# First cross attention of a two-layer perceiver block: the value bias moved behind the softmax, and the score loop written two steps at a time

## The chip, the cores and the metric

One NeuronCore of a Trainium2 chip runs the whole program. The metric is the device time of one execution in microseconds (us); the kernel before was run three times, with a median of 615.28 us (614.71 to 615.48).

## The reference, cut to what matters

`x` is (2, 128, 128), the context `ctx_1024` is (2, 2048, 128). Two layers follow each other; each is a cross attention into the context, an attention and a feed-forward part, each added to `x`. The change touches only the first cross attention of layer 0 (16 heads of 8 dimensions):

```
qh, kh, vh = proj(ln(x), Wq, bq), proj(ctx, Wk, bk), proj(ctx, Wv, bv)   # y = x @ W.T + b, split in 16 heads
scores = einsum('bhqd,bhkd->bhqk', qh, kh) / sqrt(8)
attn   = softmax(scores, axis=-1)
out    = einsum('bhqk,bhkd->bhqd', attn, vh)
x      = x + concat(out) @ Wo.T + bo
```

The weights of a softmax row sum to 1, so a bias added to every value row comes out of the sum as that same bias. `bv` is not zero in the inputs.

## The kernel before, in words

Every engine has its own hand-written program; they are ordered by counting semaphores alone. All inputs of the first stages come by DMAs that SyncE (SP) issues in one queue.

**Setup.** SP loads `x`, the constants, `w_x0` (`wx0`, all weights and biases of the first cross attention) and the transposed context `ctxT` in four pieces. TensorE (PE) computes queries (L617) and keys (L623, eight chunks of 512 keys). ScalarE (ACT), VectorE (DVE) and GpSimd (POOL) split each key chunk into three bf16 parts. SP writes these parts to DRAM (`write_keys`, L375) and gathers them back into `Kst` in the layout that the score matmuls want (`gather_keys`, L386 and L389): first pairs 0 and 1 of heads for batch 0, then pairs 2 and 3, then (behind the writes of the batch 1 keys) pairs 4 to 7, and then batch 1. Each gather is one DMA of ones and two of key rows. A group of heads may start when its gather has landed (`kst_in`). Five weight loads for later stages stand behind the gathers.

**Values.** PE makes the values in 8 chunks of 4 tiles of 128 context rows, with two PSUM banks in turn (L625 to L634). Each tile takes two fp32 matmuls into the same 128x128 square: the product with the value weights (L630, 128 rows), then a matmul with one row of ones and one row of bias that adds `bv` (L632). The profile counts each fp32 matmul as two instructions. ACT copies each finished chunk to `V0` (L1088). PE then waits until all of `V0` is there (`v_done` 8) before it goes on.

**First maxima.** `max_scores(m)` (L649, two matmuls on the two halves of the array) makes scores whose maxima over the keys DVE takes (`max_half`, L1338). Eight of them are one group's; there are 8 groups (2 batches x 4 quarters of the heads). After eight, DVE forms minus the maximum (`minus_max`, L1344 to L1347), PE turns it into a row (`turn_max`, L659), and DVE places the row in `Qst` (`place_max`, L1353), so that the score matmuls subtract it. The first eight run alone, with `keep_busy` matmuls (L706) whose results are not used in between.

**The loop** (L716) has 128 steps, 16 for each group (k = 0 to 15). Step n:
- `score(n)`: two bf16 matmuls (L673) into one of two banks; it waits until ACT has read that bank, which is the exponential of step n-2;
- on even n, while there are maxima left (n < 108), `max_scores(n/2 + 10)`, for the next group or the one after;
- at k = 15 `turn_max` of the next group;
- `weigh(n-3)`: probabilities times values, 8 fp32 instructions (L687), after ACT's exponential of step n-3 (L1103);
- at k = 5 `turn_out` of the group before (L696), which DVE then normalises.

ACT's own order is an exponential for each step, with `copy_out` of the group before (L1096) behind the one of k = 2. DVE's order is the maxima, with `minus_max` after the eighth of a group, `place_max` behind the first and `normalise` behind the fifth of the next eight. `score` at k = 0 waits for `place_max`.

**Afterwards** PE turns the normalised outputs (L736), ACT copies them to `attT` (L1110), PE applies the output weights (L742), and the next stage begins. Everything after depends on the end of this attention alone.

Of the kernel before, what the change touches and what calls it, by code (L numbers as in the profile page):

```python
# [6 lines left out]
ACT = mybir.ActivationFunctionType  # L7
# [6 lines left out]
P = 128  # L14
# [3 lines left out]
NG = 8  # L18
KT = SK // P
# [8 lines left out]
def columns(*named):  # L28

    at, where = 0, {}  # L30
    for name, n in named:
        where[name] = slice(at, at + n)
        at += n
    return where, at
# [2 lines left out]
C, C_N = columns(("ident", P), ("causal", P), ("head_of", H), ("cos", 8), ("sin", 8), ("first8", 8),  # L37
                 ("lanes", P), ("mean", P), ("q_scale", 1),
                 ("head_in4", 4))
WX0, WX0_N = columns(("q", P), ("k", P), ("v", P), ("o", P), ("bq", 1), ("bk", 1), ("bv", P), ("bo", P))  # L40
WA0, WA0_N = columns(("qkvb", 400), ("o", P), ("bb", H), ("bo", P), ("scale", P))
WF0, WF0_N = columns(("sig", 64), ("cw1", 32), ("cb1", 1), ("cw2", 2), ("table", 193), ("knots", 8), ("temp", 1),
                     ("oscale", 1), ("gamma", P), ("beta", P))
WX1, WX1_N = columns(("q", P), ("k", P), ("v", P))
# [6 lines left out]
def perceiver_kernel(nc, ins, out):  # L51
    with ExitStack() as ctx:
        def sb(name, shape, dt=F32):
            return ctx.enter_context(nc.sbuf_tensor(name, shape, dt))
# [8 lines left out]
        XN = sb("XN", [P, B, P])  # L63
        XT = sb("XT", [P, B * P])
        ctxT = sb("ctxT", [P, B * SK])
        early = sb("early", [P, WX0_N + WA0_N + WF0_N + WX1_N])
        wx0 = early[:, 0:WX0_N]
        wa0 = early[:, WX0_N:WX0_N + WA0_N]
        wf0 = early[:, WX0_N + WA0_N:WX0_N + WA0_N + WF0_N]
        wx1 = early[:, WX0_N + WA0_N + WF0_N:]  # L70
        wa1s = sb("wa1s", [P, WA1S_N])
        wf1 = sb("wf1", [P, WF1_N])
        small = sb("small", [P, 256])
# [530 lines left out]
        def _(pe):  # L604
# [20 lines left out]
            for c in range(8):  # L625
                if c >= 2:
                    pe.wait_ge(s["v_done"], c - 1)
                for i in range(4):
                    k = 4 * c + i
                    pe.matmul(banks[:, 4 + c % 2, P * i:P * (i + 1)], ctxT[:, P * k:P * (k + 1)], wx0[:, WX0["v"]],  # L630
                              start=True, stop=False)
                    m = pe.matmul(banks[:, 4 + c % 2, P * i:P * (i + 1)], cst[0:1, C["causal"]], wx0[0:1, WX0["bv"]],  # L632
                                  start=False, stop=True)
                m.then_inc(s["v_psum"], 1)  # L634

            def max_scores(m):
# [66 lines left out]
            def keep_busy(count, bank=6):  # L703

                for _ in range(count):
                    pe.matmul(banks[:, bank, :], identb[:, :], Kpart[1][:, 0:512], start=True, stop=True)  # L706
# [6 lines left out]
            turn_max(0)  # L713
            max_scores(9)
            keep_busy(2)
            for n in range(N):  # L716
                g, k = divmod(n, KT)
                score(n)
                if n < 4:
                    keep_busy(2, 7)  # L720
                if n % 2 == 0 and n + AHEAD < N:
                    max_scores((n + AHEAD) // 2)
                if k == KT - 1 and g + 1 < NG:
                    turn_max(g + 1)
                if n >= 3:
                    weigh(n - 3)
                if k == 5 and g >= 1:
                    turn_out(g - 1)
            for n in range(N - 3, N):
                weigh(n)  # L730
            turn_out(NG - 1)

# [339 lines left out]
        def _(act):  # L1072
# [25 lines left out]
            for n in range(NG * KT):  # L1098
                g, k = divmod(n, KT)
                act.wait_ge(s["scores"], n + 1)  # L1100
                if n >= 4:
                    act.wait_ge(s["pv"], n - 3)
                act.activation(PT[:, n % 4, :], banks[:, 4 + n % 2, :], ACT.Exp).then_inc(s["probs"], 1)  # L1103
                if k == 2 and g >= 1:
                    copy_out(g - 1)
            copy_out(NG - 1)

            def copy_attT(n):
                act.wait_ge(s["attT_psum"], n + 1)
                act.activation(attT[:, :, :].rearrange("p b t -> p (b t)"), banks[:, 7, P:3 * P], ACT.Copy  # L1110
                               ).then_inc(s["attT_ready"], 1)

            copy_attT(0)


            copy_xT(1)
# [743 lines left out]
def _layout(inp):  # L1860
    import numpy as np

    f = np.float32
    col = lambda v: np.asarray(v).reshape(-1, 1)
    row = lambda v, n=128: np.broadcast_to(np.asarray(v).reshape(1, -1), (n, np.asarray(v).size))
    pad = lambda a: np.concatenate([a, np.zeros((128 - a.shape[0], a.shape[1]), f)], 0) if a.shape[0] < 128 else a
    cat = lambda *xs: np.ascontiguousarray(np.concatenate([pad(x) for x in xs], 1))
    g = {k: np.asarray(v) for k, v in inp.items()}


    t = np.arange(128)
    causal = (t[:, None] <= t[None, :]).astype(f)
    head_of = (t[:, None] // 8 == np.arange(16)[None, :]).astype(f)
    inv_freq = 1.0 / 10000.0 ** (np.arange(0, 8, 2) / 8.0)
    ang = t[:, None] * inv_freq.astype(f)[None, :].astype(np.float64)
    cos = np.concatenate([np.cos(ang)] * 2, 1).astype(f)
    sin = np.concatenate([-np.sin(ang), np.sin(ang)], 1).astype(f)
    first8 = row(np.arange(8, 0, -1).astype(f))
    lanes = (t[:, None] % 16 == t[None, :] // 8).astype(f)
    const = cat(np.eye(128, dtype=f), causal, head_of, cos, sin, first8, lanes,  # L1880
                (t[:, None] // 8 == t[None, :] // 8).astype(f) / 64,
                np.where(t[:, None] // 16 % 2, 0.125, 1.0).astype(f),
                (t[:, None] // 8 % 4 == np.arange(4)[None, :]).astype(f))

    def by_dim(w):
        return w.reshape(16, 8, -1).transpose(1, 0, 2).reshape(128, -1)

    def by_block(w):  # L1890
        return w.reshape(8, 128, -1).transpose(1, 0, 2).reshape(128, -1)

    def by_lane(w):
        return w.reshape(8, 2, 8, 8, -1).transpose(1, 0, 2, 3, 4).reshape(128, -1)

    def lane_columns(w):
        return w.reshape(8, 2, 8, 8, 128).transpose(3, 1, 0, 2, 4).reshape(1024, 128).T

    lane_head = lambda v: np.repeat(v.reshape(8, 2, -1).transpose(1, 0, 2).reshape(16, -1), 8, 0)
    ln = lambda v: np.tile(v.reshape(8, 8), (16, 1))  # L1900

    arrays = {
        "x": np.ascontiguousarray(g["x"].reshape(2, 128, 128).transpose(1, 0, 2).reshape(128, 256)),
        "ctx": np.ascontiguousarray(g["ctx_1024"].reshape(32, 128, 128).transpose(1, 0, 2).reshape(128, 4096)),
        "ctxT": np.ascontiguousarray(g["ctx_1024"].reshape(4096, 128).T),
        "const": const,
        "w_x0": cat(by_dim(g["L0_xattn_Wq"]).T, by_dim(g["L0_xattn_Wk"]).T, g["L0_xattn_Wv"].T, g["L0_xattn_Wo"].T,
                    col(by_dim(g["L0_xattn_bq"])), col(by_dim(g["L0_xattn_bk"])), row(g["L0_xattn_bv"]), row(g["L0_xattn_bo"])),
        "w_a0": cat(g["L0_attn_Wq"].T, g["L0_attn_Wk"].T, g["L0_attn_Wv"].T, g["L0_attn_Wb"].T,
                    g["L0_attn_Wo"].T, row(g["L0_attn_bb"]), row(g["L0_attn_bo"]), row(g["L0_attn_scale"])),  # L1910
        "w_f0": cat(g["L0_ffn_signatures_raw"].T, g["L0_ffn_compress_w1"], col(g["L0_ffn_compress_b1"]),
                    np.concatenate([g["L0_ffn_compress_w2"], g["L0_ffn_compress_b2"].reshape(1, 2)], 0),
                    np.concatenate([g["L0_ffn_spline_w1"].reshape(64, 32), g["L0_ffn_spline_b1"],
                                    g["L0_ffn_spline_w2"].reshape(64, 16), g["L0_ffn_spline_b2"],
                                    g["L0_ffn_directions"]], 1),
                    row(g["L0_ffn_knot_values"]), row(g["L0_ffn_temperature"]), row(g["L0_ffn_output_scale"]),
                    row(g["L0_ffn_norm_gamma"]), row(g["L0_ffn_norm_beta"])),
        "w_x1": cat(g["L1_xattn_Wq"].T, g["L1_xattn_Wkv"][:, :128].T, g["L1_xattn_Wkv"][:, 128:]),
        "w_a1": cat(g["L1_attn_Wq"].T, g["L1_attn_Wk"].T, lane_columns(g["L1_attn_Wv"]), lane_columns(g["L1_attn_Wa"]),
                    lane_columns(g["L1_attn_Wg"]),  # L1920
                    lane_columns(g["L1_attn_Wo"].T).T.reshape(8, 128, 128).transpose(1, 0, 2).reshape(128, 1024)),
        "w_a1s": cat(lane_head(g["L1_attn_Wb"]).T, by_block(g["L1_attn_qcw"]), by_block(g["L1_attn_qcb"]),
                     by_block(g["L1_attn_kcw"]), by_block(g["L1_attn_kcb"]),
                     by_lane(g["L1_attn_vcw"]), by_lane(g["L1_attn_vcb"]), ln(g["L1_attn_ln_w"]), ln(g["L1_attn_ln_b"]),
                     by_lane(g["L1_attn_ba"]), lane_head(g["L1_attn_bb"])),
        "w_f1": cat(g["L1_ffn_Wg"], g["L1_ffn_We"].transpose(1, 0, 2).reshape(128, 1024), g["L1_ffn_be"]),
    }
    return arrays
# [18 lines left out]
```

## Time and profile before

The first numbers to read are the profiled execution's own time and span; then the times of the stages of this first attention, from the timelines of PE and ACT.

| what | us |
|---|---|
| median of three runs | 615.28 |
| profiled execution: time | 616.67 |
| profiled execution: span of the core | 614.9 |
| PE busy (share of the span) | 418.3 (68%) |
| DVE busy | 419.0 (68%) |
| value matmuls begin on PE | 17.05 |
| last value chunk copied by ACT begins | 60.22 |
| first `max_scores` begins | 60.87 |
| first `score` of the loop begins | 74.43 |
| last `weigh` begins | 188.88 |
| last of the five late weight loads has landed and POOL begins with it | 81.21 |

In the rows below, a timeline line gives start and duration in us, the engine, the source line, the operation with output and inputs, how many instructions were merged, and in brackets how long the engine stood idle before it and what released it. PE is the matmul, PEld the weight load of TensorE. In tables of windows, PEclk is the granted TensorE clock: 1.00 is 2.4 GHz, 0.50 is 1.2 GHz.

### The profile page before, as it was taken

How to read it: one execution, taken by the hardware profiler on the slowest of the kernel's cores; microseconds unless marked ns; L12 is line 12 of the kernel's file. 1: busy time of each engine (PE TensorE's matmuls, PEld its weight loads, DVE VectorE, ACT ScalarE, POOL GpSimd, SP SyncE). 2: the span in 40 equal slices, each digit the busy share in tenths (PEclk: the TensorE clock that was granted, in tenths of full speed). 3: DMA queues.
4: the chain of work that ended last, by engine and by line, in shares of the span. 5: the costliest groups of instructions: out<-in, count | busy, mean ns of one | idle time of the engine just before them, and what ended most of it. 6: DMA issues, size and time to landing. Idle time of an engine off the chain costs nothing.

```text
span 614.9 us, 11602 instructions
## 1 busy us (share of the span) xinstructions
PE 418.3 (68%) x4846; PEld 252.0 (41%) x4846; DVE 419.0 (68%) x867; ACT 189.0 (31%) x351; POOL 194.4 (32%) x228
## 2 busy tenths in 40 slices
PE   5999999999996433287891790747948667313555
PEld 2666233333332122146671450634625435312552
DVE  6400877777732786642898559589898898985755
ACT  3111066666673001142775243211121111100101
POOL 4830020000000000000589726933675296153000
PEclk9655899999997585598996556565656656655667
DMA  6999910000006200000000000000000000000000
GB/s 234 256 287 173 186 41 2 2 1 3 2 1 252 91 1 0 1 1 0 2 3 1 2 1 0 3 1 1 3 1 2 3 1 1 2 0 0 2 0 9
DMA packets 9917, 24.14 MB, mean 39 GB/s; under 512 B 746, under 2 KB 5994, under 8 KB 9482
## 3 DMA queue, kind: packets, MB, share of 16 engines
q1 hardware_dynamic: 9866, 23.41, 14.1%
q8 instruction: 38, 0.62, 0.4%
q14 instruction: 13, 0.11, 0.1%
HBM read 16.59 MB, written 6.82 MB: 38 GB/s over the span
## 4 chain that ended last, share of the span: by engine, by line
PE 48%; DVE 39%; ACT 5%; issue 4%; POOL 4%; POOLq 0%; DVEq 0%; ACTq 0%
PE banks L687 7%; PE banks L673 6%; DVE Qf L1679 5%; PE banks L632 4%; PE banks L630 3%; PE banks L649 3%; DVE u1T L1664 3%; DVE wqk L1682 3%; PE banks L1024 3%; PE banks L1039 2%; PE banks L904 2%; PE banks L1002 2%; DVE arena L1673 2%; PE banks L1014 2%; PE banks L706 2%
## 5 line engine op out<-in xcount | busy, mean ns | idle before, releaser
L1338 DVE TENSOR_REDUCE mx<-banks 128x2 f32<-128x1024 f32 x64 | 77.2, 1222 | 53.3 <-PE banks L649 51.6
L1103 ACT ACTIVATE PT<-banks 128x512 f32<-128x512 f32 x128 | 76.5, 597 | 49.1 <-PE banks L673 44.9
L687 PE MATMUL banks<-PT,arena 128*32 128x128 f32 x1024 | 55.2, 284 | 1.2 <-ACT OT L1096 1.2
L673 PE MATMUL banks<-Qst,arena 128*128 128x256 bf16 x256 | 50.1, 277 | 3.9 <-DVE Qst L1353 3.9
L494 POOL TENSOR_TENSOR ctxT<-arena 128x256 f32<-128x256 f32 x16 | 11.6, 731 | 109.0 <-ACT arena L1163 108.3
L992 PE MATMUL banks<-cst,early 128*128 128x128 f32 x28 | 7.8, 434 | 46.1 <-DVE early L1673 46.1
L1039 PE MATMUL banks<-arena,cst 128*128 128x224 f32 (+1 forms) x64 | 16.2, 430 | 28.7 <-POOL arena L320 21.8
L1586 DVE SCALAR_TENSOR_TENSOR arena<-banks,wa1s,arena 128x254 f32<-128x254 f32 (+2 forms) x72 | 30.9, 474 | 4.4 <-ACT arena L1192 3.4
L478 POOL MEMSET arena<- 128x1280 f32 x1 | 1.2, 1170 | 102.7 <-PE banks L687 102.7
L687 PEld LDWEIGHTS banks<-PT,arena 128*32 128x32 f32 x1024 | 21.7, 108 | 27.6 <-issue 26.5
L310 POOL TENSOR_TENSOR arena<-arena 128x192 f32<-128x192 f32 x7 | 5.2, 744 | 78.6 <-DVE arena L1690 66.3
L295 POOL TENSOR_TENSOR arena<-arena 128x256 f32<-128x256 f32 (+2 forms) x23 | 29.3, 1299 | 0.0
L612 PE MATMUL banks<-cst,XN 128*128 128x128 f32 x12 | 4.1, 445 | 36.2 <-DVE XN L1309 36.2
L1679 DVE TENSOR_TENSOR Qf<-arena 128x256 f32<-128x256 f32 (+2 forms) x24 | 27.7, 1156 | 0.8
L673 PEld LDWEIGHTS banks<-Qst,arena 128*128 128x128 bf16 x256 | 15.6, 99 | 28.8 <-issue 21.9
L1039 PEld LDWEIGHTS banks<-arena,cst 128*128 128x128 f32 x64 | 14.8, 281 | 30.2 <-POOL arena L320 22.0
L649 PE MATMUL banks<-arena,Qst 64*128 64x512 bf16 x128 | 25.6, 397 | 1.1 <-ACT arena L1088 0.7
L951 PEld LDWEIGHTS banks<-work,arena 32*64 32x64 f32 x384 | 19.4, 205 | 14.3 <-issue 14.1
L992 PEld LDWEIGHTS banks<-cst,early 128*128 128x128 f32 x28 | 5.0, 217 | 49.0 <-DVE early L1673 49.0
L904 PE MATMUL banks<-identb,arena 128*48 128x128 bf16 x128 | 16.3, 312 | 11.7 <-ACT arena L1209 11.7
L1246 ACT ACTIVATE Qst<-banks 128x1024 f32<-128x1024 f32 x6 | 6.1, 1024 | 58.7 <-PE banks L960 58.7
L632 PE MATMUL banks<-early,cst 1*128 1x128 f32 x64 | 23.8, 470 | 0.0
(376 smaller groups left out, 993.4 us busy)
## 6 DMA issues: line engine op xcount, KB each, us to landing
arena<-k_parts_dram SPq DMA_DIRECT2D x6, 768.0 KB
ctxT<-ctxT_dram SPq DMA_DIRECT2D x4, 512.0 KB, 6.2
arena<-ctx_dram SPq DMA_DIRECT2D x1, 2048.0 KB, 7.7
arena<-w_a_dram SPq DMA_DIRECT2D x1, 2048.0 KB, 12.3
k_parts_dram<-arena SPq DMA_DIRECT2D x4, 384.0 KB, 3.9
arena<-k_parts_dram SPq DMA_DIRECT2D x4, 384.0 KB
k_parts_dram<-arena SPq DMA_DIRECT2D x1, 1536.0 KB, 14.0
k_parts_dram<-arena SPq DMA_DIRECT2D x4, 256.0 KB, 3.9
```

The costliest lines, as they stand in the source:

```text
L295: return eng.tensor_tensor(PQ[R].rearrange("p (b i) r s -> p b i r s", b=B), V[c % 2][R].rearrange("p (b i) s -> p b i s", b=B)[:, :, :, N ...
L632: m = pe.matmul(banks[:, 4 + c % 2, P * i:P * (i + 1)], cst[0:1, C["causal"]], wx0[0:1, WX0["bv"]], start=False, stop=True)
L649: i = pe.matmul(banks[:, 2 * (m % 2) + hh, :], Qst[half, pair, hh, b, :], Kst[half, pair, SK * b + 512 * c:SK * b + 512 * (c + 1)], start= ...
L673: m = pe.matmul(banks[:, 4 + n % 2, 256 * i:256 * (i + 1)], Kst[:, pair, SK * b + P * k:SK * b + P * (k + 1)], Qst[:, pair, :, b, :], star ...
L687: m = pe.matmul(banks[32 * j:32 * (j + 1), 6, 0:P], V0[:, v:v + 32], PT[:, n % 4, P * j:P * (j + 1)], start=(k == 0), stop=(k == KT - 1))
L904: i = pe.transpose(half_banks[0:48, (4, 5, 0, 1)[g % 4], P * t:P * (t + 1)], Gp[:, 2 * b + c4, CH * n2 + 8 * half + t, :, :].rearrange("p ...
L951: i = pe.matmul(banks[64 * hp:64 * hp + 64, 4 + b, 64 * blk:64 * blk + 64], kN[rows, P * blk + 64 * hp:P * blk + 64 * hp + 64], DUt[rows, ...
L1039: i = pe.matmul(banks[:, bank, 0:256].rearrange("p (b t) -> p b t", b=B)[:, :, tokens], mean, src[:, :, i8, tokens], start=(i8 == 0), stop ...
L1103: act.activation(PT[:, n % 4, :], banks[:, 4 + n % 2, :], ACT.Exp).then_inc(s["probs"], 1)
L1338: dve.tensor_reduce(mx[:, m // 8, 2 * (m % 8):2 * (m % 8) + 2], banks[:, 2 * (m % 2):2 * (m % 2) + 2, :], AX_X, ALU.max).then_inc(s["max_r ...
L1586: i = dve.scalar_tensor_tensor(y[:, :, k:P], z[:, :, 0:P - k], cw[:, 4 * c8 + 3 - k:4 * c8 + 4 - k], y[:, :, k:P], ALU.mult, ALU.add)
L1679: link(dve.tensor_tensor(Pr.rearrange("p (b i) r s -> p b i r s", b=B), split(V[c % 2][R])[:, :, :, None, :].to_broadcast([P, B, 8, 4, n]) ...
```

## The change

The value bias becomes a column of `wx0` instead of a row repeated over 128 partitions, so `w_x0` is 127 columns narrower; `early` keeps its old least size. The bias matmul L632 goes. The copy of the turned output to `attT` becomes an `Identity` activation with that bias. The loop takes two steps at a time: both scores, with the maxima between them, then both weighings, which now lag by two steps. `turn_max` moves from k = 15 to behind the score of k = 13 (the 14th step), `turn_out` to the end of the pair with k = 4, and ACT's `copy_out` behind the exponential of k = 1. The `keep_busy` matmuls of the first steps number eight as before.

```diff
-("bv", P), ("bo", P))
+("bv", 1), ("bo", P))
...
-                    pe.matmul(banks[:, 4 + c % 2, P * i:P * (i + 1)], ctxT[:, P * k:P * (k + 1)], wx0[:, WX0["v"]],
-                              start=True, stop=False)
-                    m = pe.matmul(banks[:, 4 + c % 2, P * i:P * (i + 1)], cst[0:1, C["causal"]], wx0[0:1, WX0["bv"]],
-                                  start=False, stop=True)
+                    m = pe.matmul(banks[:, 4 + c % 2, P * i:P * (i + 1)], ctxT[:, P * k:P * (k + 1)], wx0[:, WX0["v"]],
+                                  start=True, stop=True)
...
-            for n in range(N):
+            for n in range(0, N, 2):
                 g, k = divmod(n, KT)
                 score(n)
                 if n < 4:
-                    keep_busy(2, 7)
-                if n % 2 == 0 and n + AHEAD < N:
+                    keep_busy(4, 7)
+                if n + AHEAD < N:
                     max_scores((n + AHEAD) // 2)
-                if k == KT - 1 and g + 1 < NG:
+                score(n + 1)
+                if k == 12 and g + 1 < NG:
                     turn_max(g + 1)
-                if n >= 3:
-                    weigh(n - 3)
-                if k == 5 and g >= 1:
+                if n >= 2:
+                    weigh(n - 2)
+                    weigh(n - 1)
+                if k == 4 and g >= 1:
                     turn_out(g - 1)
-            for n in range(N - 3, N):
+            for n in range(N - 2, N):
                 weigh(n)
...
-                if k == 2 and g >= 1:
+                if k == 1 and g >= 1:
                     copy_out(g - 1)
...
-                act.activation(attT[:, :, :].rearrange("p b t -> p (b t)"), banks[:, 7, P:3 * P], ACT.Copy
-                               ).then_inc(s["attT_ready"], 1)
+            act.activation(attT[:, :, :].rearrange("p b t -> p (b t)"), banks[:, 7, P:3 * P], ACT.Identity,
+                           bias=wx0[:, WX0["bv"]]).then_inc(s["attT_ready"], 1)
```

## Rows read from the trace of the kernel before

**Rows 1.** The chain of waits of the whole span, by engine and line.

```profile
PE banks L687 7%; PE banks L673 6%; DVE Qf L1679 5%; PE banks L632 4%; PE banks L630 3%; PE banks L649 3%; DVE u1T L1664 3%; DVE wqk L1682 3%; PE banks L1024 3%; PE banks L1039 2%; PE banks L904 2%; PE banks L1002 2%; DVE arena L1673 2%; PE banks L1014 2%; PE banks L706 2%
```

**Rows 2.** Timeline of PE, value stage and what follows it.

```profile
17.05 0.38 PE L630 MATMUL banks<-early,ctxT 128*128 128x128 f32 x2
...
21.10 0.74 PE L630 MATMUL banks<-early,ctxT 128*128 128x128 f32 x2
...
59.39 0.79 PE L632 MATMUL banks<-early,cst 1*128 1x128 f32 x2
60.87 0.60 PE L649 MATMUL banks<-arena,Qst 64*128 64x512 bf16 x2 [0.69 <-ACT arena L1088]
```

**Rows 3.** Windows: length, PE busy (instructions), PEclk, DMA share, GB/s.

```profile
21.00:60.50 39.50, 39.18 (x110) 0.50 0.99 232
61.00:65.25 4.25, 4.25 (x12) 0.50 1.04 181
...
276.00:283.00 7.00, 7.00 (x65) 1.00 0.00 0
```

**Rows 4.** Timeline of PE, two later stages of fp32 matmuls 128x128.

```profile
275.67 7.31 PE L831 MATMUL banks<-arena 128*128 128x128 f32 x64
...
589.68 6.18 PE L1045 MATMUL banks<-PT,arena 128*128 128x128 f32 x32 [3.07 <-DVE arena L1793]
```

**Rows 5.** Timeline of SP's queue: issue of the first gather's two row DMAs.

```profile
26.18 0.78 SPq L389 DMA_DIRECT2D arena<-k_parts_dram  x2
```

**Rows 6.** DMA issues of the page: row DMAs of the first two gathers, KB each.

```profile
arena<-k_parts_dram SPq DMA_DIRECT2D x4, 384.0 KB
```

**Rows 7.** Windows of the DMAs: length, PEclk, DMA share, GB/s.

```profile
26.75:31.75 5.00, 0.50 0.95 165
31.75:36.50 4.75, 0.50 1.04 175
36.50:45.50 9.00, 0.50 1.02 365
```

**Rows 8.** Timeline of PE, steady loop with maxima.

```profile
98.89 0.39 PE L649 MATMUL banks<-arena,Qst 64*128 64x512 bf16 x2
99.20 0.43 PE L687 MATMUL banks<-PT,arena 128*32 128x128 f32 x8
99.56 0.39 PE L673 MATMUL banks<-Qst,arena 128*128 128x256 bf16 x2
99.89 0.43 PE L687 MATMUL banks<-PT,arena 128*32 128x128 f32 x8
...
100.57 0.39 PE L649 MATMUL banks<-arena,Qst 64*128 64x512 bf16 x2
```

**Rows 9.** Timeline of weight loads, last weighings behind the loop.

```profile
188.12 0.59 PEld L687 LDWEIGHTS banks<-PT,arena 128*32 128x32 f32 x24 [0.21 <-issue]
188.88 0.16 PEld L687 LDWEIGHTS banks<-PT,arena 128*32 128x32 f32 x8 [0.16 <-ACT PT L1103]
```

**Rows 10.** Timeline of PE, first score of groups 0, 2 and 7.

```profile
74.43 0.39 PE L673 MATMUL banks<-Qst,arena 128*128 128x256 bf16 x2
...
104.42 0.28 PE L673 MATMUL banks<-Qst,arena 128*128 128x256 bf16 x1 [0.56 <-DVE Qst L1353]
...
177.10 0.39 PE L673 MATMUL banks<-Qst,arena 128*128 128x256 bf16 x2 [0.56 <-DVE Qst L1353]
```

**Rows 11.** Timeline of DVE around the same change of group.

```profile
99.32 1.23 DVE L1338 TENSOR_REDUCE mx<-banks 128x2 f32<-128x1024 f32 x1 [0.46 <-PE banks L649]
...
100.99 0.17 DVE L1347 SCALAR_TENSOR_TENSOR mrow<-small,mrow 128x4 bf16<-128x4 f32 x1
...
103.67 0.69 DVE L1353 CAST Qst<-banks 2x512 bf16<-2x512 f32 x1 [1.39 <-PE banks L659]
```

**Rows 12.** Timeline of ACT, ten exponentials in the last group.

```profile
182.10 6.72 ACT L1103 ACTIVATE PT<-banks 128x512 f32<-128x512 f32 x10 [0.24 <-PE banks L673]
```

**Rows 13.** Groups of ACT: count, busy us, mean ns; an Identity with bias.

```profile
L1082 ACT ACTIVATE arena<-banks,early 128x512 bf16<-128x512 f32 x8 | 5.5, 688 | 5.2 <-PE banks L623 5.2
```

More of the change, by code:

```diff
@@ L39 @@
                  ("head_in4", 4))
-WX0, WX0_N = columns(("q", P), ("k", P), ("v", P), ("o", P), ("bq", 1), ("bk", 1), ("bv", P), ("bo", P))
+WX0, WX0_N = columns(("q", P), ("k", P), ("v", P), ("o", P), ("bq", 1), ("bk", 1), ("bv", 1), ("bo", P))
 WA0, WA0_N = columns(("qkvb", 400), ("o", P), ("bb", H), ("bo", P), ("scale", P))
@@ L65, in perceiver_kernel @@
         ctxT = sb("ctxT", [P, B * SK])
-        early = sb("early", [P, WX0_N + WA0_N + WF0_N + WX1_N])
+        early = sb("early", [P, max(2496, WX0_N + WA0_N + WF0_N + WX1_N)])
         wx0 = early[:, 0:WX0_N]
@@ L69, in perceiver_kernel @@
         wf0 = early[:, WX0_N + WA0_N:WX0_N + WA0_N + WF0_N]
-        wx1 = early[:, WX0_N + WA0_N + WF0_N:]
+        wx1 = early[:, WX0_N + WA0_N + WF0_N:WX0_N + WA0_N + WF0_N + WX1_N]
         wa1s = sb("wa1s", [P, WA1S_N])
@@ L1103, in _ @@
                 act.activation(PT[:, n % 4, :], banks[:, 4 + n % 2, :], ACT.Exp).then_inc(s["probs"], 1)
-                if k == 2 and g >= 1:
+                if k == 1 and g >= 1:
                     copy_out(g - 1)
             copy_out(NG - 1)
-            def copy_attT(n):
-                act.wait_ge(s["attT_psum"], n + 1)
-                act.activation(attT[:, :, :].rearrange("p b t -> p (b t)"), banks[:, 7, P:3 * P], ACT.Copy
-                               ).then_inc(s["attT_ready"], 1)
-            copy_attT(0)
+            act.wait_ge(s["attT_psum"], 1)
+            act.activation(attT[:, :, :].rearrange("p b t -> p (b t)"), banks[:, 7, P:3 * P], ACT.Identity,
+                           bias=wx0[:, WX0["bv"]]).then_inc(s["attT_ready"], 1)
             copy_xT(1)
@@ L1907, in _layout @@
         "w_x0": cat(by_dim(g["L0_xattn_Wq"]).T, by_dim(g["L0_xattn_Wk"]).T, g["L0_xattn_Wv"].T, g["L0_xattn_Wo"].T,
-                    col(by_dim(g["L0_xattn_bq"])), col(by_dim(g["L0_xattn_bk"])), row(g["L0_xattn_bv"]), row(g["L0_xattn_bo"])),
+                    col(by_dim(g["L0_xattn_bq"])), col(by_dim(g["L0_xattn_bk"])), col(g["L0_xattn_bv"]), row(g["L0_xattn_bo"])),
         "w_a0": cat(g["L0_attn_Wq"].T, g["L0_attn_Wk"].T, g["L0_attn_Wv"].T, g["L0_attn_Wb"].T,
```

## The prediction

> **What bounds the kernel now.** I read the chain of waits first. In it the three matmul lines of the attention loop (L687, L673, L649) and the two of the value stage (L630 and L632) hold some 23% of the span [rows 1]; the two value lines are 7% by themselves, in a stage that makes only 32 tiles. So the second view is PE's timeline there. The value matmuls run from 17.05 without a gap to 59.39 + 0.79 = 60.18, two for each tile. At first one costs 0.41 us (ten from 17.05 to 21.10), then 0.72 us (53 from 21.10 to 59.39) [rows 2]. The price nearly doubles because the granted clock is 0.50, the 1.2 GHz level, from 21 us on, although PE counts as busy throughout [rows 3]. Nothing else holds the stage: the first maxima at 60.87 wait for ACT's last value copy alone [rows 2]. In front of the loop and in it I then read the DMA windows (when are the keys there?), one steady pair of steps, and one change of group.
>
> In the steady loop PE goes from one product to the next with no idle time: maxima 0.31, weighing 0.36, score 0.33, weighing 0.36, score 0.32, together 1.68 us for two steps (98.89 to 100.57) [rows 8]. PE sets the pace there. At a change of group it stands: the score waits 0.56 us for the row of maxima that DVE places [rows 10], and DVE had itself waited 1.39 us for PE's turn [rows 11].
>
> **The change, part by part.**
>
> *Value stage.* The 32 bias matmuls go. What a remaining one costs when it follows its like is not shown in this stage; there is a near row, the same shape in a later stage: 64 instructions in 7.31 us, so 0.228 us for a matmul of two, at full clock [rows 3, 4]. At the low clock, the next one: 32 instructions in 6.18 us, 0.39 us each, with the clock rising near the end [rows 4]. The stage then ends between 17.05 + 32 x 0.228 = 24.3 and, if the clock falls at 21.1 as now, 17.05 + 18 x 0.228 + 14 x 0.39 = 26.6. The upper bound is the old price: ten matmuls to 21.10, then 22 x 0.72, end at 37.0. ACT's copy of a chunk, as many columns as an exponential and so at most 0.67 us [rows 12], fits beside the 0.91 that PE needs for the next. With ACT's last copy the maxima could start 0.7 us later (60.18 to 60.87 now), so at 25.0 to 27.3, at worst at 37.7.
>
> *What is late next.* The keys. The first gather is issued at 26.18 [rows 5] and moves two times 384 KB [rows 6] and 16 KB of ones (2 partitions x 2 pairs x 2048 keys in bf16), 0.80 MB. From 26.75 on the queue moves 165 GB/s [rows 7], so its last byte comes at 26.75 + 4.9 = 31.6. Its other end is the end of the second gather, where the rate jumps to that of the writes queued behind, 36.5 [rows 7]. I take 32.6: near the lower end, because the jump shows that the queue is worked in order, plus 1 us for the signal and rings that lag (an estimate). None of these DMAs, nor what they wait for, depends on the value stage. So PE stands idle for 5 to 7 us, starts at the low clock as it does now (0.50 from 61.00 to 65.25 [rows 3]), and the first maxima move from 60.87 to 32.6: **28.3 us** off, where the matmuls alone would give 36.
>
> The Trainium skill (DMA: Bandwidth & Descriptors, "Queues, rings and completion order") says that completion is not in order of issue across the 16 rings, only within each. That is the case of the late keys among the rivals; the sharp jump of the rate speaks for rings that run together.
>
> *Later keys.* The gather for groups 2 and 3 lies behind 3.15 MB of writes. They end near 45.5 (9 us at 365 GB/s), and its 1.6 MB at 165 to 175 GB/s end at 55 [rows 7]. Its first use is in step 12. The loop will begin at 32.6 + 13.6 (74.43 less 60.87 [rows 2, 10]) = 46.2, and step 12 comes six pairs later, two of them longer by the eight extra matmuls, so not before 46.2 + 6 x 1.58 = 55.7. It is a close thing. The batch 1 keys, 3.2 MB more, are there by 75 and are first used in step 44, after 80. I cost both at nothing; if a ring lags, 0 to 2 us.
>
> *Loop, steady pairs.* The new order is score, maxima, score, weighing, weighing. Score and maxima keep their prices whatever follows. A weighing that follows a weighing is shown behind the loop: three sets of loads from 188.12 to 188.88, 0.25 us each [rows 9]. So the pair costs 0.33 + 0.31 + 0.33 + 0.25 + 0.36 = 1.58 us, 0.10 less. Does another engine allow it? DVE needs 1.23 for a pair [rows 11], ACT two exponentials at 0.67 at most [rows 12]. The second score now waits for the exponential of two steps before. That one starts 0.42 after its score, lasts 0.60, and is over about as PE comes to the weighings, a full pair before the bank is needed. So 52 pairs with maxima (54 less the first two): **5.2 us**. The ten pairs without maxima take 1.36 now (0.68 a step by ACT's ten in 6.72 [rows 12]) and become ACT's, at some 1.30: **0.6 us**.
>
> *Loop, changes of group.* Five groups take 177.10 - 104.42 = 72.68 us [rows 10], of which 38 pairs x 1.68 and 2 x 1.36 are steady work; 6.1 us, or 1.22 a group, are the turn of the maxima, the wait for their placing, the turn of the output and the wait for `copy_out`. With the turn in the 14th step, DVE places the row (0.69 us [rows 11]) more than 2 us before the next group begins, and the copy comes a pair earlier than its reader. What stays is less than 1.22 - 0.56 = 0.66, the two turns; I take 0.36 for them (an estimate). New is that PE may wait at the turn: `minus_max` is over at 101.16, while by PE's new order the turn comes 0.64 behind the maxima of k = 12, which stand at 100.57 [rows 8, 11], so at 101.2 less what the pair before saves. That wait is about 0.1, and behind it PE holds the two weighings, for which ACT waits only a pair later. Its bounds are 0 and a whole maxima step of DVE, 1.23. So 1.22 becomes 0.46, for 6.5 changes (group 0 has no output before it, group 7 no maxima after): **4.9 us**; with the upper bound nothing, or 3 us lost.
>
> *The rest.* An `Identity` with a bias takes 0.69 us at 512 columns [rows 13]; the new one passes 256 and replaces a copy of as many, so it costs between nothing and, if it were all extra, 0.69; I take 0.05, since the engine passes the same columns. The narrower `w_x0` is nothing: the key matmuls wait for the query chain, not for it.
>
> Sum: 28.3 + 5.2 + 0.6 + 4.9 - 0.05 = 39.0 us, from 616.67 to 577.7 for the profiled execution. That execution lies 1.4 us above the median of the runs, so the median goes from 615.28 to **576.3**.
>
> **The rivals.** *The value matmul keeps its price.* Its 128-row load might not hide behind the matmul before it. The Trainium skill (TensorE: Matmul & The Clock Gate, "Measured speedup vs the span model") states as much: loads overlap a matmul in flight only where the row group differs. Here, all row groups would be the same. For it: the stage's 0.41 and 0.72 now, where loads alternate between 128 rows and one. Against it: 0.228 in a stage of equal row groups at full clock [rows 4], where by that rule no load hides. If the old price and the low clock hold, the maxima start at 37.7 instead of 32.6: 5.1 less, 581.4.
>
> *The keys land late*, with the second gather: 36.5 and the same 1 us, so 4.9 later than I take, 581.2. For it: no wait of the trace shows that landing. Against: the rate's jump.
>
> *The loop gives nothing.* `turn_max` waits a whole reduction each time, or exponentials end a step late and the pair stays at 1.68: then 10.7 are missing, 587.0. For it: the minima are ready within 0.1 us of the turn. Against: DVE and ACT have 0.3 us or more to spare in each pair.
>
> *Slower: the clock falls in the loop.* In the value stage it fell while PE was busy all the time [rows 3]; if the reordered loop lost it too, a pair would cost about 1.7 times as much (as the value matmul, 0.41 to 0.72 [rows 2]), 2.7 us, 63 us more over 62 pairs; less 28.3 and 5.5 that is 29 slower, 644. It decides once more than half of the loop is at 0.50. Against it: the loop now holds 1.00 with the same matmuls and gets denser, not thinner.
>
> **How the numbers follow.** The forecast 72%, its own range 571 to 581; the value price 9%; late keys 7%; the loop without gain 9%; the clock 2%; 1% that gains and losses cancel. The range 570 to 586 takes in the forecast's tails (landing 31.6 to 35, the turn's wait, a clock window sooner or later in the first maxima, about 1 us) and the two rivals at 581, and leaves most of the loop rival outside. Faster by over 0.2% (about what a measurement of this kernel tells from none): 0.97; within 0.01; slower 0.02.
>
> **What would show it.** In the trace after: value matmuls every 0.23 to 0.45 us that end before 27; PE idle until the first maxima, released by a DMA, at 32 to 34; then 13.6 us to the loop; pairs of 1.58 with two weighings together; no wait of a group's first score for L1353; the loop's first score to last weighing down from 114.5 (74.43 to 188.88 [rows 9, 10]) to about 104. Wrong would be: maxima released by ACT's value copy at 37 or later; a PE wait of over 0.5 us at `turn_max`; a clock of 0.50 inside the loop.

## The result, and the profile after

The changed kernel takes 578.4 us (median of four runs, 577.4 to 579.75) where the kernel before took 615.38 in the runs beside it: a ratio of 0.9396 (0.9369 to 0.9424). Forecast were 576.3 and a range of 570 to 586. One slow execution of run e1 below (687.84 us) is left out of its numbers. The profiled execution took 579.75 us, with a span of 577.4 (before: 616.67 and 614.9). The span splits like this, each mark read from the timeline of PE:

| stretch | before | after | difference | forecast |
|---|---|---|---|---|
| start to first maxima | 60.87 | 33.10 | -27.77 | -28.3 |
| first maxima to first score | 13.56 | 13.84 | +0.28 | 0 |
| first score to last `turn_out` | 115.27 | 105.75 | -9.52 | -10.7 |
| last `turn_out` to next layer norm's turn | 6.87 | 7.31 | +0.44 | +0.05 |
| all later stages | 418.33 | 417.44 | -0.89 | 0 |
| span | 614.9 | 577.44 | -37.46 | -39.0 |

The chain of waits by line, after. The value line (now L630) is no longer among the first fifteen; the three loop lines (L671, L685, L647) have 14%, before 16% [rows 1].

```profile
PE banks L671 6%; PE banks L685 5%; DVE Qf L1676 5%; DVE u1T L1661 4%; PE banks L647 3%; DVE wqk L1679 3%; PE banks L1024 3%; PE banks L1039 3%; PE banks L904 2%; DVE arena L1670 2%; PE banks L1002 2%; PE banks L704 2%; PE banks L1014 2%; DVE mx L1335 1%; DVE OT L1757 1%
```

Timeline of PE, after: the value stage, the first maxima and one steady pair. It answers to [rows 2] and [rows 8].

```profile
17.14 7.55 PE L630 MATMUL banks<-early,ctxT 128*128 128x128 f32 x64
33.10 0.61 PE L647 MATMUL banks<-arena,Qst 64*128 64x512 bf16 x2 [8.41 <-DMA arena<-k_parts_dram]
...
51.15 0.39 PE L671 MATMUL banks<-Qst,arena 128*128 128x256 bf16 x2
51.47 0.39 PE L647 MATMUL banks<-arena,Qst 64*128 64x512 bf16 x2
51.79 0.39 PE L671 MATMUL banks<-Qst,arena 128*128 128x256 bf16 x2
52.12 0.65 PE L685 MATMUL banks<-PT,arena 128*32 128x128 f32 x16
52.69 0.39 PE L671 MATMUL banks<-Qst,arena 128*128 128x256 bf16 x2
```

The 32 value matmuls are one block of 7.55 us, 0.236 each. PE then stands for 8.41 us, and what ends the wait is a gather of keys, no longer ACT's value copy. A pair takes 52.69 - 51.15 = 1.54 us (1.68 before); the two weighings together 0.57.

Windows of PE, after (length, busy and instructions, PEclk, DMA share, GB/s), to set beside [rows 3]:

```profile
17.00:25.00 8.00, 7.69 (x65) 1.00 1.04 330
...
33.10:38.00 4.90, 4.90 (x14) 0.50 1.03 303
38.50:72.60 34.10, 33.98 (x375) 1.00 1.04 201
76.00:79.00 3.00, 3.00 (x30) 0.50 0.77 213
80.00:152.00 72.00, 70.81 (x1047) 1.00 0.01 3
```

The value stage now runs wholly at full clock. The first maxima start at the low one, as before. The fourth line is new: in the loop the clock is at 0.50 for 3.4 us (75.9 to 79.3). What stands ahead of it is this stop of PE, between the two matmuls of one `score`:

```profile
72.35 0.28 PE L671 MATMUL banks<-Qst,arena 128*128 128x256 bf16 x1
74.63 0.27 PE L671 MATMUL banks<-Qst,arena 128*128 128x256 bf16 x1 [2.00 <-issue]
...
77.74 1.08 PE L685 MATMUL banks<-PT,arena 128*32 128x128 f32 x16
```

"issue" means that no semaphore held it: the second half of the product simply came 2.00 us late. The two weighings at 77.74 then take 1.08 us, not 0.65.

A change of group, after: PE, then DVE; it answers to [rows 10] and [rows 11].

```profile
101.02 0.22 PE L657 MATMUL banks<-identb,mrow 128*2 128x128 bf16 x1
...
103.32 0.39 PE L671 MATMUL banks<-Qst,arena 128*128 128x256 bf16 x2
```

```profile
100.88 1.22 DVE L1335 TENSOR_REDUCE mx<-banks 128x2 f32<-128x1024 f32 x1
102.13 0.69 DVE L1350 CAST Qst<-banks 2x512 bf16<-2x512 f32 x1
```

PE turns the maxima at 101.02 without waiting, DVE first finishes a reduction and places the row until 102.82, and the group's first score at 103.32 finds it there, with 0.50 us to spare. All of PE's waits on the loop's own lines, 46 to 155 us (total, times, longest):

```profile
PE banks L671 <- issue: 2.0, 1, 2.0
PE banks L657 <- DVE mrow L1344: 0.8, 2, 0.5
...
```

Before, the same view had 3.9 us in seven waits for the placing and 1.2 us in seven for `copy_out`. Both are gone; two short waits at `turn_max` are new.

### The profile page after: what moved, and what is told of

Same layout as the page of the kernel before. It is cut to its first block, busy times and chain, and to the rows that moved or that the text cites. A ratio compares the mean times of both kernels' runs of the same rounds, so it can differ in the third digit from the quotient of the medians.

```text
span 577.4 us, 11474 instructions
## 1 busy us (share of the span) xinstructions
PE 375.2 (65%) x4782; PEld 233.7 (40%) x4782; DVE 419.5 (73%) x867; ACT 187.9 (33%) x351; POOL 194.4 (34%) x228
## 4 chain that ended last, share of the span: by engine, by line
DVE 41%; PE 41%; issue 5%; POOL 5%; ACT 4%; DMA 2%; SPq 1%; POOLq 0%; DVEq 0%; ACTq 0%
PE banks L671 6%; PE banks L685 5%; DVE Qf L1676 5%; DVE u1T L1661 4%; PE banks L647 3%; DVE wqk L1679 3%; PE banks L1024 3%; PE banks L1039 3%; PE banks L904 2%; DVE arena L1670 2%; PE banks L1002 2%; PE banks L704 2%; PE banks L1014 2%; DVE mx L1335 1%; DVE OT L1757 1%
## 5 line engine op out<-in xcount | busy, mean ns | idle before, releaser
L1103 ACT ACTIVATE PT<-banks 128x512 f32<-128x512 f32 x128 | 75.2, 597 | 48.9 <-PE banks L671 46.0
L671 PE MATMUL banks<-Qst,arena 128*128 128x256 bf16 x256 | 49.8, 280 | 2.2 <-issue 2.0
L685 PE MATMUL banks<-PT,arena 128*32 128x128 f32 x1024 | 43.4, 281 | 0.1
L647 PE MATMUL banks<-arena,Qst 64*128 64x512 bf16 x128 | 25.8, 400 | 8.4 <-DMA arena<-k_parts_dram 8.4
L685 PEld LDWEIGHTS banks<-PT,arena 128*32 128x32 f32 x1024 | 25.5, 110 | 12.7 <-issue 11.8
L671 PEld LDWEIGHTS banks<-Qst,arena 128*128 128x128 bf16 x256 | 15.9, 99 | 25.9 <-issue 21.2
L1258 ACT ACTIVATE work<-banks 64x512 f32<-64x512 f32 x7 | 7.7, 1098 | 49.7 <-PE banks L992 49.7
L1076 ACT ACTIVATE XT<-banks 128x256 f32<-128x256 f32 x6 | 2.3, 384 | 64.2 <-PE banks L612 64.2
```

Of the source, the lines that this page charges most:

```text
L647: i = pe.matmul(banks[:, 2 * (m % 2) + hh, :], Qst[half, pair, hh, b, :], Kst[half, pair, SK * b + 512 * c:SK * b + 512 * (c + 1)], start= ...
L671: m = pe.matmul(banks[:, 4 + n % 2, 256 * i:256 * (i + 1)], Kst[:, pair, SK * b + P * k:SK * b + P * (k + 1)], Qst[:, pair, :, b, :], star ...
L685: m = pe.matmul(banks[32 * j:32 * (j + 1), 6, 0:P], V0[:, v:v + 32], PT[:, n % 4, P * j:P * (j + 1)], start=(k == 0), stop=(k == KT - 1))
```

## The experiments

They ran in three sets, on three chips; the kernel before took 616.44, 616.17 and 615.73 us there, so ratios are compared. The changed kernel itself ran again with the second and third set (e7, e11).

### One half of the change at a time: e1 and e2

e1 has the value bias behind the softmax and the old loop; e2 the new loop and the old bias matmul.

```diff
 # e1: the kernel after, but
-            for n in range(0, N, 2):        # and the body of the pair
+            for n in range(N):              # the old body; copy_out behind k == 2
 # e2: the kernel before, but
-            for n in range(N):
+            for n in range(0, N, 2):        # the new body; copy_out behind k == 1
```

> The bias part alone, with the loop of the kernel before. By the terms of the prediction the first maxima start at 33.1 us as in the kernel after, released by the keys' DMA, which is 27.8 us sooner. Theory A (a PE stall of 2.0 us with the clock lost behind it, seen in the trace after at 72.6, comes from DMA traffic that now runs under the loop): the old loop is disturbed too, 589.5 to 592 us. Rival B (the stall belongs to the new loop order): the old loop keeps its 115.3 us, 587.5 to 588 us.

> The loop part alone, with the bias matmuls and their place. The first maxima start at 60.9 us as before, and the DMAs are over some 5 us after the loop begins. Theory A: no stall, 52 pairs with maxima at 1.55 instead of 1.68 and quiet changes of group, 13 to 14 us gained: 601.5 to 602.5 us. Rival B: the stall of 2 us and the low clock behind it stay in the loop, 9.5 us gained as in the kernel after: 605.5 to 606 us.

Measured: e1 589.36 us (589.32, 589.36 and 592.85), ratio 0.958 (0.9552 to 0.9607); e2 602.48, ratio 0.9774 (0.9753 to 0.9794). In e1 the first maxima wait for the keys as in the whole change, and its loop takes 115.31 us, with seven waits of 0.57 for the placing: that of the kernel before. PE in e1, then its waits on the score line, 47 to 163 us (total, times, longest):

```profile
33.74 0.61 PE L647 MATMUL banks<-arena,Qst 64*128 64x512 bf16 x2 [8.97 <-DMA arena<-k_parts_dram]
```

```profile
PE banks L671 <- DVE Qst L1348: 4.0, 7, 0.6
```

Two of e1's times lie between its two theories and one above both, but its trace is that of rival B: the transfers run under the old loop too (DMA share 1.03 from 60 to 71 us, packets of the instruction queue q8 at 61.06 and 72.43), and PE does not stop. So the transfers alone don't make the stop.

In e2 the first maxima are at 61.01, and the loop takes 101.65 us (74.50 to 176.15), 13.6 less than before, with no stop of PE. One pair of it, from maxima to maxima, 1.55 us:

```profile
99.89 0.39 PE L649 MATMUL banks<-arena,Qst 64*128 64x512 bf16 x2
...
100.54 0.65 PE L687 MATMUL banks<-PT,arena 128*32 128x128 f32 x16
...
101.44 0.39 PE L649 MATMUL banks<-arena,Qst 64*128 64x512 bf16 x2
```

So each half is a cause by itself. Whether they add up is not told by the times: 4.2% and 2.26% make 6.46%, the whole change gives 6.04%, and the missing 0.42% (2.6 us) is no more than the three intervals, of 0.2 to 0.3% to either side, leave open. The traces do show a loss. The loop that gained 13.6 us where it began at 74.5 gained 9.5 where it began at 46.94. In the two further profiles of the change (e7, e11) it gained 12.4 and 12.3 (102.84 and 102.99 us), so most of the loss belongs to the one execution. What lies behind the last `turn_out` took 424.75 us in that one, 426.7 and 426.3 in those two: differences of 2 us between single profiles are not all the loop's.

### Do the values bound the start? e3

Each value matmul is made twice, with the same result, so the stage has 64 fp32 matmuls again, as many as before the change, but all of 128 rows.

```diff
-                    m = pe.matmul(..., ctxT[:, P * k:P * (k + 1)], wx0[:, WX0["v"]], start=True, stop=True)
+                    for _ in range(2):
+                        m = pe.matmul(..., ctxT[:, P * k:P * (k + 1)], wx0[:, WX0["v"]], start=True, stop=True)
```

> The kernel after with each value matmul issued twice into the same square (the second overwrites the first), so 64 fp32 matmuls of 128 rows stand where before there were 32 of 128 rows and 32 of one row. Theory A (it is the change between 128-row and one-row products that cost 0.41 us a matmul and the clock): 0.236 us each, clock 1.00 throughout, the stage ends at 32.3 us, the keys still come last at 33.1, and the first maxima begin at full clock: 576 to 578.5 us, so not slower than the kernel after (578.4). Rival B (it is the number of fp32 matmuls): 0.41 us to 21 us and 0.72 us after that, the stage ends near 60 us, 604 to 606 us.

Measured: 579.71 us, ratio 0.939 (0.9357 to 0.9423), that of the whole change. Timeline and window of PE in e3:

```profile
17.04 14.46 PE L631 MATMUL banks<-early,ctxT 128*128 128x128 f32 x128
33.51 0.39 PE L648 MATMUL banks<-arena,Qst 64*128 64x512 bf16 x2 [2.02 <-DMA arena<-k_parts_dram]
```

```profile
17.00:31.50 14.50, 14.49 (x129) 1.00 0.90 244
```

The median lies above the 576 to 578.5 expected, and the first maxima began at full clock but lost it 0.3 us later (0.50 from 33.82 to 37.23). The stage itself tells two things. Twice the value work is free, since PE waits for the keys in either case. And 64 matmuls in the stage take 14.46 us, not 43.1 as in the kernel before: 0.226 each at full clock throughout. What was dear there was the one-row matmul between the 128-row ones, in time (0.41 us each already at full clock [rows 2]) and in the clock. e3 changes one thing more, since the bias product added into the square and the second product of e3 overwrites it. That is not the reason: the later stage of [rows 4], at 0.228 us a matmul and full clock, adds 16 products into one square (`start=(k == 0)` at L831 of the kernel before).

### Does the order of the loop give the pair its gain? e5, e6, and the change again (e7)

e5 keeps all but the order inside the pair: score, maxima, weighing, score, weighing. e6 turns the maxima in the last pair of a group.

```diff
 # e5
                 score(n)
 ...
                     max_scores((n + AHEAD) // 2)
+                if n >= 2:
+                    weigh(n - 2)
                 score(n + 1)
 ...
-                    weigh(n - 2)
                     weigh(n - 1)
 # e6
-                if k == 12 and g + 1 < NG:
+                if k == 14 and g + 1 < NG:
```

> The kernel after with its two weighings of a pair apart again (score, maxima, weighing, score, weighing), all else the same. Theory A (the gain of a steady pair is the weighing that follows a weighing): the pair goes from 1.55 to 1.68 us, 52 pairs, some 7 us slower: 584.5 to 586.5 us, with pairs of 1.68 in the trace. Rival B (the gain of the loop is the turn of the maxima and the lag of two steps, and neighbours don't matter): 578 to 579.5 us.

> The kernel after with the turn of the maxima in the last pair of a group (behind the score of k = 15) instead of behind that of k = 13. Theory A (the change of group is quiet because DVE gets to place the maxima a pair early): the first score of each of 7 groups waits for the placing again, 0.4 to 0.6 us, against 0.1 to 0.5 us of waiting at the turn that goes: 579 to 582 us. Rival B (writing two steps at a time is enough, the earlier turn gives nothing): 577 to 578.5 us, with no wait for the placing in the trace.

> The kernel after once more, for the spread of its runs and of the stall on one chip. Theory A (the stall of 2 us is an instruction fetch that loses against key packets): a stall in the loop with DMAs under it, of another length or at another fetch, 577 to 580 us. Rival B (it belongs to a place in the program): 2.0 us behind the same score of step 31.

Measured: e5 585.35 us, ratio 0.9496 (0.9474 to 0.9517); e6 579.25, 0.9401 (0.9381 to 0.942); e7 579.25, 0.9401 (0.9375 to 0.9426). A steady pair of e5, from maxima to maxima, is 1.70 us, with 0.36 for each weighing:

```profile
92.13 0.39 PE L647 MATMUL banks<-arena,Qst 64*128 64x512 bf16 x2
92.46 0.43 PE L685 MATMUL banks<-PT,arena 128*32 128x128 f32 x8
92.82 0.39 PE L671 MATMUL banks<-Qst,arena 128*128 128x256 bf16 x2
93.14 0.43 PE L685 MATMUL banks<-PT,arena 128*32 128x128 f32 x8
93.50 0.39 PE L671 MATMUL banks<-Qst,arena 128*128 128x256 bf16 x2
93.83 0.39 PE L647 MATMUL banks<-arena,Qst 64*128 64x512 bf16 x2
```

So two weighings in a row are what makes the pair shorter: with them apart the old pair is back, and 6.1 us of the gain with it.

In e6 the waits for the placing come back, shorter (waits of PE, 46 to 155 us):

```profile
PE banks L671 <- DVE Qst L1350: 2.4, 7, 0.3
```

In its trace a group takes 13.11 us (100.96 to 114.07) against 12.83 in the change (turn to turn, 101.02 to 113.85), so 0.28 for each of seven. That is 2.0 us, which the times don't show: e6 and e7 have the same median on the same chip, with intervals of 1.2 and 1.6 us to either side. That the early turn spares the wait is shown; whether it spares time is not.

### What stops PE in the loop? e4, and the change again (e7, e11)

Two waits on SP hold the gather of batch 1's keys of pairs 4 to 7 and the five late weight loads until the loop is well on its way, so that the DMAs are nearly idle from 60 to 84 us.

```diff
+            sp.wait_ge(s["pv"], 44)
             gather_keys(4, 8, 1, 4)
+            sp.wait_ge(s["pv"], 118)
             # the five late weight loads
```

> The kernel after with the gather for pairs 4 to 7 of batch 1 held until 44 steps are weighed, and the five late weight loads until 118 are. Theory A (the 2.0 us stall at 72.6 us is PE's own instruction fetch, of 16 KB, behind key packets): with the DMAs idle there the stall and the low clock behind it (three more us) vanish, a smaller one may come where the held gather runs; 574 to 576 us. Rival B (a stall at that place of the program whatever the DMAs do): unchanged, 578 to 579 us.

Measured: 577.86 us, ratio 0.9366 (0.9342 to 0.9389), between the two ranges. DMA queues from 68 to 76 us (packets, MB, share of 16 engines), the kernel after and then e4:

```profile
q1 hardware_dynamic: 582, 1.45, 102.4%
q8 instruction: 1, 0.02, 1.3%
q14 instruction: 1, 0.01, 0.6%
```

```profile
q8 instruction: 1, 0.02, 0.9%
```

In both one packet of 16 KB comes over q8, the instruction queue. In the kernel after it travels among full data queues, in the trace at 71.7, and PE stops at 72.63. In e4's profile (575.41 us, the fastest of its five executions) it travels alone, nothing stops, the clock stays at 1.00, and the loop takes 101.87 us, as in e2. The two further profiles of the change (e7, then e11) have a stop at the same instruction, so the place is fixed, as e7's rival B has it, and the length is not, as its theory A has it:

```profile
72.78 0.27 PE L671 MATMUL banks<-Qst,arena 128*128 128x256 bf16 x1 [1.03 <-issue]
```

```profile
72.62 0.27 PE L671 MATMUL banks<-Qst,arena 128*128 128x256 bf16 x1 [0.76 <-issue]
```

In e8 and e10 below, which hold the same transfers back, a stop comes while the held gather runs, at 95.28 (1.01 us) and 92.75 (1.41). So code that comes late behind data is the best account of it, but it is argued and not shown, and not complete. Another packet of q8, at 60.6 us in the kernel after, comes under as much load (DMA share 1.04 from 60 to 71) and is followed by a delay of only 0.34 us, within the weighings at 63.25. e4's own held gather (share 0.85 from 84 to 96) stops nothing. And it takes the new loop as well: e1's old loop ran through such transfers without a stop, and e5 above, whose pair is as long as the old one, has one of 0.2 us. The gain over runs is open too: by the ratios (0.9366 against 0.9378, 0.9396 and 0.9401) e4 lies only 0.7 to 2.2 us below the change, with intervals that overlap.

### Can the start come earlier? e8, e9, e10, and the change once more (e11)

e8 splits the first gather into its two pairs, with a wait for the second before the fifth `max_scores`, runs 24 `keep_busy` matmuls while PE would stand idle, and has e4's two holds. e9 is the same without the holds, and puts the gather for groups 2 and 3 ahead of the writes of batch 1. e10 is e9 with the holds.

```diff
 # e8, e9, e10
-            gather_keys(0, 2, 0, 0)
+            gather_keys(0, 1, 0, 0)
+            gather_keys(1, 2, 0, 5)
 ...
+                if m == 4:
+                    pe.wait_ge(kst_in[5], 16 * 3)
 ...
+            keep_busy(24)                   # before the first maxima
 # e9, e10
-            write_keys(4, 8)
             gather_keys(4, 8, 0, 2)
+            write_keys(4, 8)
```

> The kernel after with three things added: the first gather cut in two by pair of heads (the second waited for only at the fifth maxima), 24 spare matmuls between the values and the first maxima so that the clock stays up, and the DMAs held as in the run with the DMAs held. Theory A (the landing of the first gather sets the start): the first maxima at 30.5 to 31 us instead of 33.1, at clock 1.00, then 12.2 to 12.6 us to the loop instead of 13.8: 572.5 to 575 us. Rival B (the start is set by something else that ends at 33, or the spare matmuls are late): 576 to 579 us.

> The kernel after with the first gather cut in two, the 24 spare matmuls, and the gather for pairs 4 to 7 of batch 0 issued ahead of the writes of the batch 1 keys; nothing held. Theory A (after the split start the next bound is the landing of that gather, 2.7 us of waiting in the run before): first maxima at 30.6, first score at 42.1, no wait for keys in the loop, a stall of PE's instruction fetch of 1 to 3 us still in it: 571 to 575 us. Rival B (the keys of batch 1 then come too late, since their writes start 9 us later and the queue waits for them): a wait of PE at the maxima of step 44, 575 to 579 us.

> The same with the last gather and the late weights held as before. Theory A: as e9_order, with the stall moved to where the held gather runs: 570 to 574 us. Rival B (holding only moves the stall, and the later gather is needed sooner than it comes): not faster than e9_order.

> The kernel after on the same chip as the two others, to compare with: 577 to 580 us. Theory A (the fetch stall varies from one execution to the next): its runs spread by 3 us or more, more than the 2 us of the kernel before. Rival B (the stall is the same each time): they spread no more than those of the kernel before.

Measured: e8 578.87 us, ratio 0.9404 (0.9383 to 0.9424); e9 572.81, 0.9304 (0.9286 to 0.9322); e10 573.67, 0.9329 (0.9298 to 0.9361); e11 577.4, 0.9378 (0.9353 to 0.9404). In e8 the first maxima come at 30.55, but the loop then meets the next late transfer:

```profile
55.50 0.39 PE L652 MATMUL banks<-arena,Qst 64*128 64x512 bf16 x2 [2.66 <-DMA arena<-k_parts_dram]
```

These are the keys of group 2, and e8's expectation fails on them. The first score comes at 42.05, 4.9 us earlier than in the change; this wait takes 2.66 of it, and the median is close to that of the change on the same chip (579.25, e7). The profiled execution, at 574.78 us the fastest of five, does keep a gain; why the others don't is not shown. e9 takes the wait away by order alone. Timeline and window of PE in e9:

```profile
30.57 0.39 PE L650 MATMUL banks<-arena,Qst 64*128 64x512 bf16 x2
...
42.08 0.39 PE L674 MATMUL banks<-Qst,arena 128*128 128x256 bf16 x2
```

```profile
30.50:42.00 11.50, 11.50 (x57) 1.00 1.03 161
```

The first maxima come 2.5 us earlier than in the change, and from there to the first score it takes 11.5 us and not 13.8, since the clock holds 1.00. No wait for keys is left. e9 beats both kernels: its interval lies apart from that of the change on the same chip (e11). With the holds (e10) nothing is won: the stop of PE is 1.41 us instead of 2.34, and the median is no better. e11's executions spread by 4.45 us, those of the kernel before on that chip by 3.3, so they tell little between its two theories.

## Why the prediction was right, point by point

**Values and start (28.3, measured 27.77).** The step with the most in it held: the value matmul fell to 0.236 us (taken: 0.228, from a later stage), the stage ended at 24.69, within 24.3 to 26.6, and the keys then set the start. They came 0.5 us later than the 32.6 taken; 0.3 of it is a later issue (SP's at 26.48, not 26.18). e3 shows that the keys bind, e8 and e9 that an earlier landing moves the start.

The rival of the old value price is out. The Trainium skill (TensorE: Matmul & The Clock Gate, "The mechanism", the section in which the rule of the prediction stands) says that a load overlaps a matmul in flight only where the row group differs. By that rule no load would have hidden in this stage, as all its matmuls use the same rows; the trace does not agree: a load takes 0.19 us, yet an instruction, two to a matmul, starts every 0.118 us here and every 0.113 in e3. The dear case is the one in which the rows differed. The rival of the late keys (37.5) is out too, by the landing before 33.10.

**Steady pairs (5.2, measured 7.0).** The form was right and its size too small. I took 0.25 + 0.36 for two weighings, but they take 0.57 to 0.58 together, and the pair is 1.545 instead of 1.58: 52 x 0.135 = 7.0. e5 shows that the order does it.

**Changes of group (4.9).** A group takes 12.83 us, eight pairs of 1.545 and 0.47 more; forecast were 0.46 in place of 1.22. The account behind it was less exact, and that 0.47 meets 0.46 is partly luck. The two turns were put at 0.36 and a wait at 0.10; in the trace the pair with `turn_max` is 0.31 longer than a steady one and that with `turn_out` 0.16, with no wait in most groups. And the row is placed 0.50 us before its first reader, not over 2, because a whole reduction of DVE lies between turn and placing. The wait at `turn_max` was 0.29 and 0.49 us in two groups.

**What the loop lost (forecast: nothing).** By e2, 13.6 us were to be had against the 10.7 of the forecast: 7.0 and 4.9, and the 1.7 that remain, for the ten pairs without maxima (0.6 forecast) and the two ends. The profiled execution had 9.5. The 4.1 between, pair against pair, are the stop (2.00), the stretch at the low clock (one pair of 2.63 instead of 1.545 and its edges, 1.54), the delay in the weighings at 63.25 (0.34) and one of the two waits at `turn_max` (0.23; e2 has the other too). That -9.5 came near the -10.7 forecast is luck: 2.9 more than forecast was to be had, and 4.1 of it was lost. The step that was wrong is "Later keys", costed at nothing because each landing was held against its first use alone. In the change the keys were in time (in e3's trace a maxima waits 0.48 us for some); but traffic that used to run beside the values now ran under the loop. Of the ten traces in which key gathers run under a loop written in pairs, nine have a stop of PE (all but e4). The clock at 0.50 in the loop, named as what would show the forecast wrong, did occur, for 3.4 us.

**The end (0.05, measured 0.44).** The `Identity` is not the reason by itself: it takes 0.47 us where the copy took 0.38, so 0.09. The rest is the output product L742 at the low clock, 1.23 us for what took 0.87.

**Against the median.** The sum missed by 1.5 us on the profiled span. Another 0.5 lies around the span, 2.3 us after and 1.8 before. From the profiled execution to the median it is the same 1.4 us in both kernels, so the median missed by 2.1.

## What to carry to other kernels

When the busiest line of a stage goes, read what the next stage needs from the DMA windows, not from the waits: nothing in the trace before waited for keys, and the keys set the new time. Moving a stage earlier also moves it under transfers that it never met, so ask what those do to it, beside whether its data is there. Products of like shape in a row are worth trying wherever PE sets the pace.

## What was not expected of the hardware

- A one-row fp32 matmul between 128-row ones costs more than its share: pairs of the two took 0.81 us at full clock, two 128-row ones 0.45 (e3). PE counted as busy in both, yet the granted clock fell to 0.50 at 21 us in the one and stayed at 1.00 for all 14.5 us in the other.
- Two weighings in a row take 0.57 us, apart 0.36 each (e5).
- PE can stop for 0.2 to 3.46 us (e5, e3) in the middle of a dense loop, with no semaphore to show for it, in these traces within 3 us of a packet of the instruction queue and only while key gathers or weight loads run. With the stops of 2.00 us (after) and 3.46 (e3) came 3.4 and some 7 us at 0.50, with one of 2.34 (e9) none: its window from 74 to 78 us has a clock of 1.00.
